# Scores ahead of maxima in the beats of an attention stage

## The diff under test

On TensorE's list, the scores of a beat stand ahead of its maxima, except in beats where the scores are the first of a group. The lists of the other engines stay as they are.

```diff
             for t in range(T0, T_END):
                 s = t - LA
+                if 0 <= s < NC1 and s % BEATS1:
+                    scores(s)
                 if 0 <= t < NC1:
                     maxima(t)
                 if t % BEATS1 == 1 and 1 <= t // BEATS1 <= NG1:
                     turn_max(t // BEATS1 - 1)
-                if 0 <= s < NC1:
+                if 0 <= s < NC1 and s % BEATS1 == 0:
                     scores(s)
                 if s >= 3 and (s - 3) // 2 < TPB * NG1:
                     values(*divmod((s - 3) // 2, TPB), (s - 3) % 2)
```

## What the kernel has to compute

```python
q = query @ Wq + bq
kv = context @ Wkv + bkv
...
scores = jnp.einsum('bhid,bhjd->bhij', q, k) * SCALE
attn = jax.nn.softmax(scores, axis=-1)
out = jnp.einsum('bhij,bhjd->bhid', attn, v)
...
return out @ Wout + bout
```

## Baseline

| what | value |
| --- | --- |
| time, median of 3 runs | 1353.49 us (1352.83 to 1363.31) |
| profiled execution, time | 1353.23 us |
| profiled execution, span | 1351.5 us |
| TensorE busy | 1157.1 us (86%) |
| VectorE busy | 736.9 us (55%) |
| ScalarE busy | 536.5 us (40%) |
| 710 to 1000 us: TensorE idle beside maxima, behind VectorE reductions | 4.5 us, 4 times |

### Its profile

One profiled execution on the slowest core, in us unless ns is written; L12 is line 12 of the kernel. 1 busy time (PEld: TensorE's weight loads), 2 busy tenths in 40 slices (PEclk: granted clock), 3 DMA queues, 4 the chain that ended last, 5 costly groups with the idle time before them and its releaser, 6 DMA issues. The chain is left out here.

```text
span 1351.5 us, 20546 instructions
## 1 busy us (share of the span) xinstructions
PE 1157.1 (86%) x6794; PEld 764.0 (57%) x6795; DVE 736.9 (55%) x1374; ACT 536.5 (40%) x1096; POOL 406.6 (30%) x443
## 2 busy tenths in 40 slices
PE   4799887199999999997548988889987999999987
PEld 1324334199999999997213444354434755555544
DVE  5576742165566456543356756658616534444447
ACT  2176552053355335522505545547551422223210
POOL 4122446342244224300502212110001336666520
PEclk9688765589999999999668988989897899999999
DMA  3410200233224222300542443212007442222243
GB/s 106 184 51 1 79 29 24 78 100 99 89 80 133 97 72 95 114 21 28 170 135 87 121 106 93 95 56 68 21 1 260 164 164 74 76 77 80 70 147 107
DMA packets 82559, 123.44 MB, mean 91 GB/s; under 512 B 17618, under 2 KB 54953, under 8 KB 82226
## 3 DMA queue, kind: packets, MB, share of 16 engines
q1 hardware_dynamic: 72018, 94.92, 21.5%
q0 software_dynamic: 10464, 27.52, 6.3%
HBM read 89.06 MB, written 35.39 MB: 92 GB/s over the span
## 5 line engine op out<-in xcount | busy, mean ns | idle before, releaser
L1779 DVE TENSOR_REDUCE M<-S 128x2 f32<-128x1024 f32 x128 | 153.8, 1220 | 41.4 <-PE S L1390 37.8
L1675 ACT ACTIVATE PT<-S 128x512 f32<-128x512 f32 x256 | 138.8, 593 | 84.1 <-PE S L1414 82.1
L222 POOL TENSOR_TENSOR w12l<-stage,w12h 128x1024 fp32r<-128x1024 f32 x28 | 67.9, 2427 | 200.0 <-ACT w12h L216 199.9
L2055 PE MATMUL pg<-W,hold 128*128 x248 | 121.0, 610 | 2.8 <-ACT hold L2137 1.2
L1198 DVE TENSOR_TENSOR HTm0l<-HFm,HTm0h 128x320 fp32r<-128x320 f32 x128 | 121.8, 952 | 1.0
L1204 DVE TENSOR_TENSOR HFm<-Um,SGm 128x320 f32<-128x320 f32 x128 | 62.3, 487 | 80.1 <-ACT SGm L1167 79.7
L1167 ACT ACTIVATE SGm<-Gm 128x320 f32<-128x320 f32 x128 | 56.0, 438 | 118.3 <-PE Um L1125 117.5
L1138 PE MATMUL Ym<-w3h,HTm0h 128*128 128x256 f32 x320 | 93.3, 292 | 0.0
L910 DVE TENSOR_REDUCE M<-S 128x2 f32<-128x1024 f32 x64 | 76.9, 1222 | 29.5 <-PE S L426 29.1
L1390 PE MATMUL S<-KS,QS 48*128 48x512 f32 x256 | 69.5, 541 | 26.5 <-issue 9.4
L1138 PE MATMUL Ym<-w3h,HTm0l 128*128 128x256 f32 x320 | 90.4, 283 | 0.0
(11 more groups left out here) (273 smaller groups left out, 2475.3 us busy)
## 6 DMA issues: line engine op xcount, KB each, us to landing
stage<-in_W12T SPq DMA_DIRECT2D x32, 512.0 KB, 6.7
stage<-in_W3T SPq DMA_DIRECT2D x16, 512.0 KB, 3.7
W<-in_fc1T SPq DMA_DIRECT2D x2, 3840.0 KB, 24.7
KS<-scrk SPq DMA_DIRECT2D x96, 64.0 KB, 2.3
QS<-scrq SPq DMA_DIRECT2D x96, 64.0 KB, 2.2
W<-yk SPq DMA_DIRECT2D x16, 384.0 KB, 7.9
xs<-zeros POOLq DMA_DIRECT2D x10, 512.0 KB, 4.5
XSm<-xs SPq DMA_DIRECT2D x8, 640.0 KB, 4.9
```

The source lines that it names most:

```text
L222: pool.tensor_tensor(ew.part(1, s, c), ew.stage[:, c % STAGES, :], ew.part(0, s, c).bitcast(F32), ALU.subtract).then_inc(ew.low_done, 1)
L1675: act.activation(PT[:, at % SLICES, 2 * hp + j, :], S2[:, j, :], ACT.Exp, scale=HP ** -0.5).then_inc(exp_done, 1)
L1779: dve.tensor_reduce(M[:, n % 3, at:at + 2 * TPB + 1:2 * TPB], out[:, :, :], AX.X, ALU.max).then_inc(S1.done(("max", c)), 1)
L2055: m = pe.matmul(H[:, c % 2, :], XST[:, c % 2, k, :], W1[:, k, bass.ds(e, 1), :], start=(k == 0), stop=(k == KD - 1))
```

## Forecast, written ahead of the run

With scores and maxima sharing TensorE, about 710 to 980 us, no engine was taken to be alone in front. Minus 2, plus 2 to 8 us was summed to about 3 us later: 1356 us, range 1346 to 1364 us.

## Measured

Slower: a run takes 1.5% more time than it did.

| what | before | after |
| --- | --- | --- |
| time, median of 10 runs each | 1353.78 us | 1379.12 us (1364.43 to 1383.22) |
| ratio of the times | | 1.0146, 95% interval 1.0105 to 1.0188 |
| profiled execution, time | 1353.23 us | 1376.28 us |
| its span | 1351.5 us | 1374.5 us |
| first to last pair of scores, starts | 710.13 to 999.47 us | 709.42 to 1021.48 us |

The kernel became slower by 1.46%. Ratios leave out runs over 1.5% above the fastest of the same kernel (here one of the kernel after, 1386.67 us) and are worked out over all the others, so that they can differ from the ratio of the medians, which is 1.0187 here. In the two profiled executions nearly all of the loss lies in the stretch with scores: that grew from 289.3 to 312.1 us, by 22.7 of the 23.0 us between the spans.

What follows compares the result with a forecast made beforehand.

Steps and rivals of the forecast that it cites:

- Only waits can change: Scores, values, maxima becomes scores, maxima, values in a beat; TensorE issues the same three, no work added or removed.
- The late transposition: Transposed maxima, gating shift and values' copy, start 0.33 us later: 5 us more in 16 groups, about half hidden.
- The first beat of a group: Maxima stay ahead there, so the next beat's scores wait for ScalarE's exponentials: about 0.3 us, in 16 groups 5 us.
- Waits of the maxima that scores fill: Four maxima waits behind VectorE's reductions, 4.5 us, each take in one scores pair of 0.33 us: 1 to 2 us gained.
- The waits of the maxima for VectorE's work on the remainders of the projections: 4.5 us behind projections, not counted as gain: ScalarE's copy precedes the exponentials, so scores put first wait themselves.
- The other side: Scores ahead of stalled maxima feed ScalarE; most of 9 us and half of 16 us go: about 1338 us, chance 0.09.

## Review

### Why the prediction was wrong

Forecast were 1356 us, 0.2% slower, and a range to 1364 us; measured were 1379.12 us, 1.46% slower. The direction was right, the size was not. By its own terms (5 us and half of 5 us, less 1 to 2 us) the sum is nearer 6 than 3 us, which makes little of the difference.

**The main cause.** TensorE transposes the maxima once in a group, and ScalarE's negation and then its copy of the old values wait for that, and the next group's values for the copy. The way takes 1.16 us. With the scores ahead they no longer lie inside it, and TensorE stands idle 0.87 us there in place of at most 0.44 us, 14 times. Its granted clock then falls more: the mean of 720 to 1000 us went from 0.94 to 0.88, and the last two groups ran at half clock, 31.7 us in place of 21.8. The new order in that one beat alone cost 1.07%, with a mean clock of 0.91; the old order back in that beat alone gave a ratio of 0.9992 and a clock of 0.94; the values freed from the transposition by swapping two ScalarE instructions gave 0.9970 and again 0.94; and with the hole filled by useless products, the delay left as it was, the ratio was 1.0015 with a mean clock of 0.98.

**"Only waits can change."** This is the step that failed: since the same products are issued in another order, only waits were counted, at a fixed speed of TensorE. But the speed changed with the waits. An estimate for the profiled execution: at a mean clock of 0.94 and two levels, 0.50 and 1.00, half clock covers 2 x 0.06 x 280 = 34 us of that stretch before, and 2 x 0.12 x 280 = 67 us after, with some 24 us more from 1000 to 1024 us. A beat with maxima took 2.16 us at half clock and 1.47 at full clock, so these 57 us more cost about 57 x (1 - 1.47 / 2.16) = 18 us. The holes themselves went from 5.3 to 12.1 us, 6.8 us more. Together that is some 25 us, where the spans differ by 23.0 us.

**The late transposition, 0.33 us in 16 groups, half of it hidden.** That the transposition starts one pair of scores later and holds up the values was named, and its place was right. TensorE's hole grew by 0.43 us or more in 14 groups, hidden nowhere in them: 6 to 7 us where some 2.5 us were counted.

**The first beat of a group, 0.3 us.** There the maxima stay ahead, and the next beat's scores were to wait for ScalarE. From its scores to the values of the next beat it went from 2.06 us (914.38 to 916.44) to 2.29 us (917.08 to 919.37) in the beats looked at, so 0.2 us. No loss of it shows: with the old order back in the beat of the transposition alone this irregular beat stays, and the ratio was 0.9992 (0.9969 to 1.0015).

**Waits of the maxima that scores fill, 1 to 2 us.** TensorE's idle time ahead of maxima, behind VectorE's reductions, went from 4.5 to 2.7 us. That held. The waits of the maxima for VectorE's work on the remainders of the projections, 4.5 us in 10, were not counted as a gain. They are gone from TensorE's list, but nothing was won: two beats looked at behind a projection took 2.95 us before (878.51 to 881.46) and 3.05 us after (881.19 to 884.24).

**The other side, scores ahead of stalled maxima that keep ScalarE fed.** It didn't come. The 16.0 us that it hoped to shorten were waits of weight loads; TensorE's matmuls stood idle for ScalarE only 0.4 us of them. Those weight loads wait longer after the change (53.5 us), and no loss comes of it, as 56.1 us stand in the variant with the two ScalarE instructions swapped, which was the fastest.

What stays open: why half clock held on for some 50 us in one execution of the changed kernel, and why, with only the beat of the transposition changed, another execution had it for some 30 us behind the attention. The hole alone isn't the reason of that: where half clock set in, at 973 us, TensorE waited 0.89, 0.87 and 0.75 us in one beat, and with the old order back in that beat it waited 1.37, 0.43 and 1.08 us there, its clock fell too, and was back at about 974 us, some 7 us later. Single times of the two slower kernels spread over 19 and 18 us (1364 to 1383 and 1364 to 1382, with one run of 1387 us of each left out), and only one execution of each was traced, so how the loss divides over the others isn't known.

### What to carry to other kernels

When two pieces of work change places on an in-order engine, look for what stood in the shadow of a round trip through another engine: here the scores covered 0.43 us of the way from the transposition over ScalarE back to TensorE, and of the eight beats of a group that one decided. Put the piece that starts a round trip first and the work that fills it behind it, or cut the round trip at its far end (here ScalarE copied what was ready ahead of what still had to come). And count a new hole on TensorE twice: by its length, and by what the engine's clock may do behind it.

### What the runs showed of the hardware

TensorE's granted clock moved between 0.50 and 1.00. The Trainium skill's page "TensorE: Matmul & The Clock Gate", Part 1, gives the levels as 1.2 and 2.4 GHz and says that how busy the engine has lately been sets them. The traces agree in part, with 0.98 as the mean where the holes were filled and 0.88 where they stood open; in the long stretch at half clock, below, they differ from it, and the measurement decides.

Unexpected was how small the holes are that went with the lower mean, 0.87 us once in 15 to 25 us, and how long half clock held: from about 973 to 1024 us, though TensorE is shown as busy for 9 to 10 of every 10 us from 980 to 1020 us. Part 1 of the same page of the Trainium skill reports the clock seen stuck low for 50 us or more, at a quarter of its pulses. The trace here shows some 50 us at half clock.
